# Six experts' weights loaded during attention, a ring of eight weight buffers, and the final stage joined to the experts' block

### Which function is being tuned?

```python
E, I, TOPK = (64, 192, 8)
M = B * S
CAP = 2 * (M * TOPK) // E            # 256 with the B, S = (2, 512) of this setup
...
xe = jnp.zeros((E, CAP, d), x.dtype).at[se, pos].set(xf[tok], mode='drop')
h = jax.nn.silu(jnp.einsum('ecd,edi->eci', xe, gate_proj)) * jnp.einsum('ecd,edi->eci', xe, up_proj)
ye = jnp.einsum('eci,eid->ecd', h, down_proj)
contrib = jnp.where(valid[:, None], ye[se, posc], 0.0) * flat_w[order][:, None]
out = jnp.zeros((m, d), x.dtype).at[tok].add(contrib)
...
x = _layernorm(x + _L0_ffn_ref(x, L0_ffn_router_weight, L0_ffn_gate_proj, L0_ffn_up_proj, L0_ffn_down_proj), axis=-1)
```

### Which lines change?

The large attention tiles (three pairs of weight halves, xT_hi, xT_lo and xn) are allocated outside of the attention phase, each with a second name at the same address. Gate and up weights of experts 0 to 5 are loaded into six of them, and the down weights into the other three, once the last batch's projections have read them. In the experts' block these six and two further buffers form a ring of eight, and its loads, from expert 6 on, start when the gathers of experts 0 to 3 have landed. The final stage is part of the experts' block: each sum is loaded when its own scatters are done, ScalarE normalizes (scale and bias of one activation) where VectorE did, VectorE adds two tiles with one instruction, and stores go out two tiles at a time.

```diff
@@ -44,6 +44,10 @@
 MASKED_BIAS = 10000.0
 BIG = 3.0e38
 UNITS = B * 2 * NC_
+MIX = I - P
+GU = 2 * I
+STOCK = 6
+RING = STOCK + 2
 WHOLE = 1.5 * 2 ** 23
 SLOT_PARTS = 8
 CHOICES = NT * TOPK // SLOT_PARTS
@@ -275,6 +279,8 @@
             put(b3 + 59.0, "collect", b, SLOT_PARTS - 1)
         if b + 2 == B:
             put(b3 + 80.0, "load_table", b)
+    for i in range(STOCK):
+        put(slot_start(unit(B - 1, 0, NC_ - 1)) + (10.0 if i < 4 else 32.0) + 0.1 * i, "stock", B - 1, i)
     put(-8.0, "store_w", 0)
     put(-7.9, "store_w", 1)
 
@@ -335,13 +341,30 @@
     xg = nc.dram_tensor("x2_and_gates", [TOK + CAP, XROW], F32).ap()
     acc = [nc.dram_tensor(f"residual_sum{i}", [TOK + CAP, D], F32).ap() for i in range(2)]
     halves = nc.dram_tensor("wv_wo_halves", [2, 2, P, NC_ * D], F32).ap()
-    with nc.sbuf_tensor("slots", [P, E, CAP // P], I32) as slots:
-        attention_phase(nc, x, ctx_in, ln_g, ln_b, Wq, bq, Wk, bk, Wv, bv, Wo, bo, Wr, xg, acc, slots, halves)
-        expert_phase(nc, gate_up, down, xg, acc, slots)
-    final_phase(nc, acc, out)
-
-
-def attention_phase(nc, x, ctx_in, ln_g, ln_b, Wq, bq, Wk, bk, Wv, bv, Wo, bo, Wr, xg, acc, slots, halves):
+    with ExitStack() as ctx:
+        slots = ctx.enter_context(nc.sbuf_tensor("slots", [P, E, CAP // P], I32))
+        big, late = {}, {}
+        for name, dt in ([(f"w_{half}_{w}", F32R) for w in ("k", "q", "vo") for half in ("hi", "lo")] +
+                         [("xT_hi", F32R), ("xT_lo", F32R), ("xn", F32)]):
+            at = nc.sbuf_base
+            big[name] = ctx.enter_context(nc.sbuf_tensor(name, [P, NC_, D], dt))
+            late[name] = nc.alloc_sbuf_tensor_at(f"late_{name}", [P, NC_, D], F32, offset=at)
+        attention_phase(nc, x, ctx_in, ln_g, ln_b, Wq, bq, Wk, bk, Wv, bv, Wo, bo, Wr, xg, acc, slots, halves, big, late, gate_up, down)
+        expert_phase(nc, gate_up, down, xg, acc, slots, late, out)
+
+
+def weight_stock(late):
+
+
+    flat = {name: tile[:, :, :].rearrange("p c n -> p (c n)") for name, tile in late.items()}
+    gu = [flat[name][:, 0:NC_ * GU].rearrange("p (c n) -> p c n", n=GU) for name in
+          ("w_hi_k", "w_lo_k", "w_hi_q", "w_lo_q", "w_hi_vo", "xn")]
+    dn = [flat[name][:, lo:lo + 2 * D].rearrange("p (c n) -> p c n", n=D) for name in
+          ("w_lo_vo", "xT_hi", "xT_lo") for lo in (0, 2 * D)]
+    return gu, dn
+
+
+def attention_phase(nc, x, ctx_in, ln_g, ln_b, Wq, bq, Wk, bk, Wv, bv, Wo, bo, Wr, xg, acc, slots, halves, big, late, gate_up, down):
     with ExitStack() as ctx:
         def sb(name, shape, dt=F32):
             return ctx.enter_context(nc.sbuf_tensor(name, shape, dt))
@@ -619,6 +641,18 @@
                     which = 1 if kind == "load_wo" else 0
                     for half, dst in enumerate((w_hi["vo"], w_lo["vo"])):
                         sp.dma_start(dst[:, :, :].rearrange("p c n -> p (c n)").bitcast(F32), halves[which, half, :, :]).then_inc(vo_loaded, 16)
+                elif kind == "stock":
+                    if i == 0:
+                        wait_misc(sp, ("k", unit(B - 1, 0, NC_ - 1), 0))
+                        wait_misc(sp, ("q", unit(B - 1, 0, NC_ - 1), 0))
+                    elif i == 4:
+                        sp.wait_ge(proj_filled, B * 2)
+                        sp.wait_ge(ot_lo, B * NC_)
+                    sp.dma_start(gu_stock[i], gate_up[i, :, :].rearrange("(p c) n -> p c n", c=NC_)).then_inc(stock_loaded, 16)
+                    if i == 4:
+                        for e in range(STOCK):
+                            sp.dma_start(dn_stock[e][:, 0, :], down[e, 0:P, :]).then_inc(stock_loaded, 16)
+                            sp.dma_start(dn_stock[e][P - MIX:P, 1, :], down[e, P:I, :]).then_inc(stock_loaded, 16)
...
         gate_col = [sb(f"gate_col{i}", [P, RT, 1]) for i in range(4)]
-        gu = [sb(f"gu{i}", [P, NC_, GU]) for i in range(2)]
+        gu_stock, dn_stock = weight_stock(late)
+        gu = gu_stock + [sb(f"gu{i}", [P, NC_, GU])[:, :, :] for i in range(RING - STOCK)]
         gu_hi = [sb(f"gu_hi{i}", [P, NC_, GU], F32R) for i in range(2)]
         gu_lo = [sb(f"gu_lo{i}", [P, NC_, GU], F32R) for i in range(2)]
 
...
+        r = [late[name] for name in ("w_hi_vo", "w_lo_vo", "xT_hi", "xT_lo")]
+        more = [late[name] for name in ("w_hi_k", "w_lo_k", "w_hi_q", "w_lo_q")]
...
+        def loads(e):
+
+            return e // RING + (1 if e % RING >= STOCK else 0)
+
         e_const = sem("e_const")
-        gu_loaded = [sem(f"gu_loaded{i}") for i in range(2)]
-        dn_loaded = [sem(f"dn_loaded{i}") for i in range(2)]
+        gu_loaded = [sem(f"gu_loaded{i}") for i in range(RING)]
+        dn_loaded = [sem(f"dn_loaded{i}") for i in range(RING)]
...
         block = ctx.enter_context(nc.Block())
 
         @block.sync
         def _(sp):
-            for e in range(E):
-                i = e % 2
-                if e >= 2:
-                    sp.wait_ge(gu_lo_done, e - 1)
+            for i in range(4):
+                sp.wait_ge(gathered[i], 16 * RT)
+            for e in range(STOCK, E):
+                i = e % RING
+                if e >= RING:
+                    sp.wait_ge(gu_lo_done, e - RING + 1)
                 sp.dma_start(gu[i][:, :, :], gate_up[e, :, :].rearrange("(p c) n -> p c n", c=NC_)).then_inc(gu_loaded[i], 16)
-                if e >= 2:
-                    sp.wait_ge(dn_lo_done, e - 1)
+                if e >= RING:
+                    sp.wait_ge(dn_lo_done, e - RING + 1)
                 sp.dma_start(dn[i][:, 0, :], down[e, 0:P, :]).then_inc(dn_loaded[i], 16)
                 sp.dma_start(dn[i][P - MIX:P, 1, :], down[e, P:I, :]).then_inc(dn_loaded[i], 16)
 
+            def tiles(src, b):
+                return src[b * S:(b + 1) * S, :].rearrange("(t p) d -> p t d", p=P)
+
+            for i, home in ((0, r), (1, more)):
+                sp.wait_ge(scattered[i], (E // 2) * (16 * RT))
+                sp.wait_ge(gu_lo_done, E)
+                sp.wait_ge(dn_lo_done, E)
+                for b in range(B):
+                    sp.dma_start(home[b][:, :, :], tiles(acc[i], b)).then_inc(loaded[i][b], 16)
+            for b in range(B):
+                for t in range(0, NT, 2):
+                    sp.wait_ge(f_normed, b * NT + t + 2)
+                    sp.dma_start(out[b, t * P:(t + 2) * P, :].rearrange("(t p) d -> p t d", p=P), r[b][:, t:t + 2, :]).then_inc(stored, 16)
+            sp.wait_ge(stored, 16 * B * (NT // 2))
+
         @block.gpsimd
         def _(pool):
+            pool.memset(power[:, :], -0.5)
             pool.memset(ident[:, :], 0.0).then_inc(e_const, 1)
...
@@ -1405,6 +1477,21 @@
                     gather(e + AHEAD_X)
             for i in range(2):
                 pool.wait_ge(scattered[i], (E // 2) * (16 * RT))
+
+            def join(b):
+                for i in range(2):
+                    pool.wait_ge(loaded[i][b], 16)
+                for t in range(NT // 2, NT):
+                    pool.tensor_tensor(r[b][:, t, :], r[b][:, t, :], more[b][:, t, :], ALU.add).then_inc(f_joined, 1)
+
+            join(0)
+            for b in range(B):
+                if b + 1 < B:
+                    join(b + 1)
+                pool.wait_ge(f_moments, b + 1)
+                pool.tensor_scalar(var[:, b, :], mv[:, b, :, 1], EPS, 0.0, ALU.add, ALU.add).then_inc(f_var, 1)
+                pool.wait_ge(f_var, b + 1)
+                pool.tensor_tensor(rstd[:, b, :], var[:, b, :], power[:, :], ALU.pow).then_inc(f_rstd, 1)
 
         @block.tensor
@@ -1466,18 +1553,20 @@
         def _(act):
             def high_gu(e):
                 i = e % 2
-                act.wait_ge(gu_loaded[i], (e // 2 + 1) * 16)
+                if loads(e):
+                    act.wait_ge(gu_loaded[e % RING], loads(e) * 16)
                 if e >= 2:
                     act.wait_ge(gu_done, e - 1)
-                act.activation(gu_hi[i][:, :, :], gu[i][:, :, :], ACT.Copy).then_inc(gu_hi_done, 1)
+                act.activation(gu_hi[i][:, :, :], gu[e % RING], ACT.Copy).then_inc(gu_hi_done, 1)
...
                 weigh(e)
                 if e + 3 < E:
                     high_gu(e + 3)
+            for b in range(B):
+                act.wait_ge(f_shift, b + 1)
+                for t in range(NT):
+                    act.activation(r[b][:, t, :], r[b][:, t, :], ACT.Identity, bias=shifted[:, b, t:t + 1],
+                                   scale=rstd[:, b, t:t + 1]).then_inc(f_normed, 1)
 
         @block.vector
         def _(dve):
...
             def moments(b):
-                dve.wait_ge(loaded[b], 32)
-                for t in range(NT // 2):
-                    dve.tensor_tensor(r[b][:, t, :], r[b][:, t, :], more[b][:, t, :], ALU.add)
+                for i in range(2):
+                    dve.wait_ge(loaded[i][b], 16)
+                dve.tensor_tensor(r[b][:, 0:NT // 2, :], r[b][:, 0:NT // 2, :], more[b][:, 0:NT // 2, :], ALU.add)
                 dve.drain()
                 for t in range(NT):
```

(63 more changed lines are left out.)

### Where does the old version spend its time?

The page is one execution under the profiler, slowest core; times in us unless marked ns, Lnnn a source line. Parts: engine busy times, 40 slices in busy tenths (PEclk is TensorE's granted clock), DMA queues, the critical chain, the costliest instruction groups (busy, mean ns, idle before and its releaser), DMA issues. The chain is left out here.

```text
span 1405.5 us, 27314 instructions
## 1 busy us (share of the span) xinstructions
PE 1182.8 (84%) x10800; PEld 914.7 (65%) x10800; DVE 969.7 (69%) x1618; ACT 740.4 (53%) x1094; POOL 756.3 (54%) x767
## 2 busy tenths in 40 slices
PE   3988899999978989899875479999999999899930
PEld 2755566556655557556543478888888888888820
DVE  5667557795578864697662667777777777777727
ACT  4343444555335453354452057777777777767720
POOL 4023024443234842658576447777777777777635
PEclk9999999999999999999997689999999999999965
DMA  8515001021021211100101169999999999999968
GB/s 276 182 60 180 1 1 61 33 90 62 1 95 32 91 61 31 65 11 23 61 6 61 47 218 283 267 268 277 276 283 289 280 280 276 274 272 286 268 117 301
DMA packets 94543, 212.42 MB, mean 151 GB/s; under 512 B 16848, under 2 KB 28368, under 8 KB 92112
## 3 DMA queue, kind: packets, MB, share of 16 engines
q1 hardware_dynamic: 62672, 139.29, 29.7%
q0 software_dynamic: 31744, 71.37, 21.7%
HBM read 153.82 MB, written 56.80 MB: 150 GB/s over the span
## 5 line engine op out<-in xcount | busy, mean ns | idle before, releaser
L1397 POOL DMA_INDIRECT residual_sum<-y,slots x128 | 244.3, 1909 | 121.2 <-ACT y L1509 101.7
L738 POOL TENSOR_SCALAR_AFFINE_SELECT p<-p 128x256 f32<-128x256 f32 x256 | 124.6, 507 | 314.1 <-ACT p L1033 310.7
L1132 DVE TENSOR_REDUCE neg_max<-pair 128x2 f32<-128x1024 f32 (+3 forms) x256 | 195.4, 817 | 43.2 <-PE pair L868 42.2
L1423 PE MATMUL ps_gu<-exT_hi,gu_hi 128*128 128x256 f32 x768 | 223.7, 291 | 0.2 <-issue 0.2
L1423 PE MATMUL ps_gu<-exT_hi,gu_lo 128*128 128x256 f32 x768 | 218.3, 284 | 0.0
L1423 PE MATMUL ps_gu<-exT_lo,gu_hi 128*128 128x256 f32 x768 | 218.2, 284 | 0.0
L1033 ACT ACTIVATE p<-pair 128x1024 f32<-128x1024 f32 (+1 forms) x192 | 158.8, 879 | 86.6 <-PE pair L890 86.0
L1537 DVE TENSOR_TENSOR gu_lo<-gu,gu_hi 128x1536 fp32r<-128x1536 f32 x64 | 112.6, 1759 | 125.3 <-ACT gu_hi L1472 125.3
L1389 POOL DMA_INDIRECT xe<-x_and_gates,slots x128 | 144.1, 1126 | 41.3 <-issue 27.6
L1423 PEld LDWEIGHTS ps_gu<-exT_hi,gu_hi 128*128 128x128 f32 x768 | 149.0, 194 | 0.5 <-issue 0.5
L1423 PEld LDWEIGHTS ps_gu<-exT_lo,gu_hi 128*128 128x128 f32 x768 | 148.4, 193 | 0.0
(11 more groups left out here) (214 smaller groups left out, 2735.1 us busy)
## 6 DMA issues: line engine op xcount, KB each, us to landing
gu<-in_gate_up SPq DMA_DIRECT2D x64, 768.0 KB, 8.2
dn<-in_down SPq DMA_DIRECT2D x64, 256.0 KB, 4.3
dn<-in_down SPq DMA_DIRECT2D x64, 128.0 KB, 5.6
w_hi_vo<-wv_wo_halves SPq DMA_DIRECT2D x7, 1024.0 KB, 5.0
w_lo_vo<-wv_wo_halves SPq DMA_DIRECT2D x7, 1024.0 KB, 7.3
xn<-in_x SPq DMA_DIRECT2D x4, 1024.0 KB, 5.5
x<-in_x SPq DMA_DIRECT2D x4, 1024.0 KB, 7.3
residual_sum<-zeros SPq DMA_DIRECT2D x16, 256.0 KB, 4.2
```

What stands on the lines that cost most here:

```text
L738: last = pool.affine_select(out=corner, in_=corner, compare_op=ALU.is_ge, fill=0.0, base=0, pattern=[[0, 2], [1, P]], channel_multiplier=-1)
L1132: last = dve.tensor_reduce(neg_max[n % 2][:, qi, heads(h)], pair_of("S", n, i, h)[:, :, at:at + width], AX.X, ALU.max, negate=True)
L1397: pool.indirect_dma_start(acc[e % 2], bass.IndirectOffsetOnAxis(ap=slots[:, e, t:t + 1], axis=0), y[e % 2][:, t, :], None, compute_op=ALU. ...
L1423: last = nc.tensor.matmul(dst, s, m, start=(n == 0), stop=(n == len(ops) - 1))
```

### What were the times without the change?

| what | value |
|---|---|
| median of 3 runs | 1406.46 us (1405.08 to 1410.38) |
| profiled execution, its own time | 1407.23 us |
| its span in the profile | 1405.5 us |
| TensorE busy | 1182.8 us (84%) |
| VectorE busy | 969.7 us (69%) |
| ScalarE busy | 740.4 us (53%) |
| GpSimd busy | 756.3 us (54%) |
| read from and written to HBM | 153.82 MB, 56.80 MB |
| first load of an expert's weights issued | 802.72 us |
| last scatter issued | 1352.70 us |
| first load of the final stage issued | 1362.97 us |

### What was expected?

The prediction took the sixteen DMA engines to bound the experts' stage, with TensorE close behind. It summed 1406.5 - 21 (bytes) - 9 (start) - 9 (end) = 1367 us, 8 times in 10 between 1350 and 1384.

### What happened to the run time?

The kernel now needs 2.7% less time.

The changed kernel takes 1368.09 us (median of 4 runs, 1367.58 to 1371.75) against 1405.77 us before (1403.19 to 1410.38). The ratio is 0.9733, with a 95% interval of 0.9711 to 0.9756: 37.7 us faster.

The account below looks back on a forecast made before the run.

Parts of the forecast that it names:

- The 21 us put down to six experts' fewer bytes: Experts' stage: moving six experts' weights, 7.1 MB, into attention frees 21 us of DMA time at 334 GB/s.
- the DMA engines as the limit after the change: Experts' stage: TensorE's 64 x 7.71 = 493 us plus the start stays about 20 us below what DMA then needs.
- The 9 us at the start and from the ring's head start: Start of experts' stage: earlier first transposes and a filled DMA hole save 9 us, part hiding behind the DMA limit.
- The first transposes: Start of experts' stage: with nothing but gathers in front, they should start near 807 us instead of 812.75.
- The hole in the DMA share between 820 and 830 us: Early experts' stage: the deep ring fills the hole that two buffers leave, where the DMA share was 0.52.
- The 9 us at the end: Final stage: earlier loads and VectorE start, four normalizing groups moved to ScalarE and a split last store save 9 us.
- VectorE's start: Final stage: VectorE, starting at 1371.51 before, starts about 4 us sooner as half the loads run beside the last odd scatter.
- The way to a slower kernel that the forecast named: Experts' gathers: weight backlog costs TensorE 0.7 us more per gather, 45 us in all, giving 1412 us; slower: chance 0.04.

### Why the total came out right, and which steps of the forecast didn't

In what follows the loop is the time from the first gate and up matmul to the start of the last weighing by ScalarE, the start is the time from the opening of the experts' block to the loop, and the tail is what comes behind the loop.

**The main cause is the time at which loads go out, not the bytes taken out of the stage.** The kernel with the six experts loaded in attention, the buffers and the final stage of the changed one, but with loads issued only two experts ahead, took 1395.4 us against 1368.1 us: 27.3 of the 37.7 us gained hang on that alone. In the kernel before, SyncE issued a load of gate and up weights only about one expert's period before its use; one that was issued at 1011.57 landed 7.7 us later, after ScalarE had waited for it for 0.52 us, and in all ScalarE waited for such loads for 36.8 us between 840 and 1300 us. With eight buffers these waits are gone, and TensorE is busy for 99.39 of 100 us. The number of buffers is not the only reason for the late issue: in SyncE's order each of these loads stood behind the down loads of the expert before and went out 4.9 us after its own buffer had been read. Whether two buffers with another order would have been enough was not tried.

**The 21 us put down to six experts' fewer bytes: the cause was named wrongly.** The forecast took a DMA share of 1.02 for the limit of the engines and priced the 7.1 MB moved into attention at 334 GB/s, 21 us. At a share of 1.06 the same engines moved 300 GB/s instead of 283. With a ring of eight and all bytes in the stage the kernel took 1378.0 us, its loop 504.2 us instead of 530.5. The 7.1 MB in attention give 9.9 us on top, by the traces 3.0 in the start and 7.0 in the loop, most of it while the ring fills and the gathers have to share. The total came near the measured one by luck: the deep ring's effect on the steady loop, which the forecast didn't price, stood in for most of the bytes. Each part was measured with the others in place (27.3 us for the early issue, 9.9 for the bytes, 9.8 for the final stage), and they add up to more than 37.7 us, so they are not shares of it.

**The forecast kept the DMA engines as the limit after the change, with TensorE's work about 20 us shorter than theirs, and that was wrong.** After the change TensorE is the limit: between 1240 and 1300 us the DMA rate falls to 185 GB/s and TensorE stays busy for 60.00 of 60 us. It also isn't the only limit near. With one of the three products of the gate and up matmuls left out, about 92 us of TensorE's work, the changed kernel took 1357.5 us, just 10.6 us less (13 by the ratios to the kernel before). Then a round of instructions sets the pace that goes back and forth between ScalarE and VectorE, from the splitting of one expert's weights to that of the next, each right behind the one before: it takes 7.52 us per expert.

**The 9 us at the start and from the ring's head start: right in kind, too large at the start.** The first transposes were forecast near 807 us and came at 813.14, in a block that opened 3.0 us later. The first expert's gathers without any load beside them still took 6.3 us from issue to first use, against 9.0 before; counted from the block's opening the start got 2.6 us shorter. The hole in the DMA share between 820 and 830 us closed as forecast (0.52 to 0.93). The loop as a whole gave 33.3 us where the forecast had 30 us for the loop and the start together.

**The 9 us at the end: 6.1 us.** The step that failed is VectorE's start, forecast about 4 us sooner. It began 22.2 us after the last weighing before, and 22.6 us after it now. The loads of the even experts' sum do go out earlier, at 1319.31, but all four go out before any of the odd sum's, and the last of them, issued at 1321.07, lands 15.1 us later. The first load of the odd sum, issued at 1329.01, runs beside them and is used 9.9 us later; before, it was the second of the eight loads and not the fifth, and the first use came 8.5 us after the first load. All of the gain comes after VectorE's start, 34.0 us before and 27.6 now. There the change has the normalization on ScalarE, the stores in halves and one addition for two tiles; no run takes these apart. With the old final stage put back the tail was 56.4 us instead of 50.1.

**The way to a slower kernel that the forecast named, a backlog of weights ahead of the gathers that makes TensorE wait more for each expert,** showed only while the ring filled. In the changed kernel the time that TensorE's loading of operands waited for gathers was 13.5 us between 840 and 1300 us, against 30.4 before. With nothing loaded in attention, TensorE's side waited up to 12.4 us for gathers between 822 and 900 us, against 3.0. Without the wait for the first gathers ahead of the loads the start took 18.0 us instead of 13.4, and the kernel 1374.4 us.

"DMA: Bandwidth & Descriptors" in the Trainium skill says, under "Issuing engines are not separate DMA queues", that transfers started by ScalarE, SyncE or GpSimd run on the same 16 DMA engines and interleave. The trace agrees: where loads issued by SyncE run beside the first gathers, which GpSimd issues, the start is 4.6 us longer.

### What carries over to other kernels?

Before a busy DMA share is taken for the limit, compare the time from a load's issue to its landing with the time from its issue to its use: if they are equal, as here with 7.7 us, the load goes out too late, and an earlier issue can bring more than fewer bytes. Then look at what held the issue: a buffer that was still being read, or another load ahead of it in the queue that waited for its own. "Trainium Kernel Development and Optimization" in the Trainium skill lists double-buffering under "Best Practices", to overlap DMA with compute; here two deep overlaps and still costs 22.6 us of loop against eight deep (519.8 and 497.2 us), so two deep isn't always enough, and the depth is worth a run of its own. And a forecast that adds a priced effect and an unpriced one can land on the right total for the wrong reason; only a run with one of them undone tells them apart.

### What did the runs show of the hardware that was not expected?

- A DMA share of 1.0 leaves room. The engines moved 278 GB/s at a share of 1.01 (before, 900 to 1200 us), 300 GB/s at 1.06 (after, 1000 to 1100 us) and 332 GB/s at 1.06 (842 to 900 us with nothing loaded in attention, when more of the traffic was weights).
- TensorE's granted clock in the loop was slightly lower when its work was thinned: 0.93 to 0.97 per 100 us between 900 and 1300 us with it busy for 79 to 83 us (the kernel before without the third product), against 0.98 to 1.00 with it busy for 92 to 96 us (the kernel before). The time didn't follow, since TensorE wasn't the limit.
- Between two traces with the same work in front of it the experts' block opened at 802.7 and at 807.2 us.
